# Moving jobs, state products, one convolution chunk and two weight transfers in a fused linear-attention and FP4 feed-forward layer

## The diff under test

The slots of the jobs are spaced a little wider, so that seven of them (64 to 70) and not four (67 to 70) fall in the last group, at units 168, 171, 173, 176, 180, 183 and 186 of 192, where before they stood at 169, 173, 179 and 185. The state product follows four units behind the last v unit of its tile instead of two. The last of the eight convolution chunks of the first stage is computed behind the units, on ScalarE and on GpSimd, instead of behind unit 22 of the last group. The last transposed load of `wdT_q` is issued in the first tile, behind the one before it, instead of in the second. The last column load of `wp` (from 768) is issued in the second tile.

```diff
--- before.py
+++ after.py
@@ -122,9 +122,9 @@
     last_group = (NG - 1) * UPG
     for n in range(LEAD, NSLOT):
 
-        pos = (n - LEAD) * (last_group + UPG // 2) // (NSLOT - LEAD)
+        pos = (n - LEAD) * (last_group + 20) // (NSLOT - LEAD)
         if pos > last_group:
-            pos = last_group + (pos - last_group) * 2 - 1
+            pos = last_group + (pos - last_group) * 22 // 20
         unit_slots.setdefault(pos, []).append(n)
 
     def job_h(j, s):
@@ -158,7 +158,7 @@
 
     def states_after(u):
 
-        return [i for i in range(max(0, 4 * (u // UPG) - 1), 4 * (u // UPG) + 4) if last_of["v", i] + 2 == u]
+        return [i for i in range(max(0, 4 * (u // UPG) - 1), 4 * (u // UPG) + 4) if last_of["v", i] + 4 == u]
 
 
     order = []
@@ -589,8 +589,6 @@
             for j in range(NT + 1):
                 if j:
                     turn_h(j - 1, 2)
-                if j == 1:
-                    turn_wd(20)
                 if j < NT:
                     load_loc(j)
                     turn_h(j, 0)
@@ -620,6 +618,7 @@
                     y.sig(e.dma_start_transpose(out=xam[:], in_=att[:]), s_tat)
                     if j == 0:
                         turn_wd(18)
+                        turn_wd(20)
                     q = CLEAD + 2 * j + 1
                     if q < NC:
                         store_loc(q)
@@ -979,8 +978,10 @@
                         sums(i0 + (0, 2, 9, 11).index(l))
                     if l in (5, 6, 14, 15):
                         norm(i0 + (5, 6, 14, 15).index(l))
-                elif l % 3 == 1:
+                elif l % 3 == 1 and l < 22:
                     conv_products(a, l // 3)
+
+            conv_products(a, CLEAD - 1)
 
 
             def silu(j, hf):
@@ -1108,8 +1109,9 @@
                     stats(2 * (g_ + 1) + (l == 12))
                 for n in unit_slots.get(u, []):
                     slot(n)
-                if g_ == NG - 1 and l % 3 == 1:
+                if g_ == NG - 1 and l % 3 == 1 and l < 22:
                     conv_sums(g, l // 3)
+            conv_sums(g, CLEAD - 1)
 
 
             for k in range(NQ):
@@ -1134,6 +1136,8 @@
                         job_out(g, nx, D)
                     n = job_h(j, 1)
                     job_product(g, n, yv(n)[:], D)
+                    if j == 1:
+                        load_cols(wp, wpT_d, 768, 256, s_wp)
                     if CLEAD + 2 * j < NC:
                         conv_sums(g, CLEAD + 2 * j)
                     if j == 0:
@@ -1153,8 +1157,7 @@
                     n = job_h(j, 2)
                     job_product(g, n, yv(n)[:, 0:SEGS[2][1]], SEGS[2][1])
                     if j == 0:
-                        for k in (2, 3):
-                            load_cols(wp, wpT_d, 256 * k, 256, s_wp)
+                        load_cols(wp, wpT_d, 512, 256, s_wp)
                     if CLEAD + 2 * j + 1 < NC:
                         conv_sums(g, CLEAD + 2 * j + 1)
```

## The program it belongs to

```python
q = elu(xn @ Wq.T) + 1;  k = elu(xn @ Wk.T) + 1;  v = xn @ Wv.T
kv_state = einsum('bhnd,bhne->bhde', k, v);  k_state = k.sum(axis=2)
attn = einsum('bhnd,bhde->bhne', q, kv_state) / max(q . k_state, 1e-6)
local = 3-tap convolution of xn along the sequence, per channel
s = (attn + local) @ Wp.T + bp
```

```python
h = silu(fq(xn) @ fq(w_gate).T) * (fq(xn) @ fq(w_up).T)     # width 2816
g = silu(fq(h) @ fq(w_down).T)
out = x + s * g
```

## Where the time went without the edit

| | |
|---|---|
| time, median of 3 runs | 1647.02 us (1645.49 to 1648.96) |
| the profiled execution's own time | 1645.99 us |
| its span, slowest core | 1644.4 us |
| spans of the 8 cores | 1636.1 to 1644.4 us |
| PE busy | 1470.0 us (89%) |
| VectorE (DVE) busy | 1158.3 us (70%) |
| GpSimd (POOL) busy | 1003.2 us (61%) |
| ScalarE (ACT) busy | 734.7 us (45%) |

### One profiled run, no edit

The page is one execution under the profiler, slowest core; times in us unless marked ns, Lnnn a source line. Parts: engine busy times, 40 slices in busy tenths (PEclk is TensorE's granted clock), DMA queues, the critical chain, the costliest instruction groups (busy, mean ns, idle before and its releaser), DMA issues.

```text
span 1644.4 us, 26466 instructions; the slowest of 8 cores (1636.1 to 1644.4 us)
## 1 busy us (share of the span) xinstructions
PE 1470.0 (89%) x7488; PEld 692.3 (42%) x7488; DVE 1158.3 (70%) x1852; ACT 734.7 (45%) x1210; POOL 1003.2 (61%) x675
## 2 busy tenths in 40 slices
PE   1588888887877769999999999999999999999997
PEld 0233333333333324544454445444544454444443
DVE  1487877787884456777777777677777777777764
ACT  3356556656565524434443444334434443343221
POOL 3456655666665456766676667666765676566443
PEclk9799998999999989999999999999999999999999
DMA  9986687797883794454445444554454445444431
GB/s 187 220 231 182 194 215 178 203 208 191 207 198 108 151 154 93 107 117 92 95 102 117 98 94 102 109 105 91 105 106 109 89 100 111 112 89 95 85 77 51
DMA packets 410609, 217.02 MB, mean 132 GB/s; under 512 B 341344, under 2 KB 387424, under 8 KB 410464
## 3 DMA queue, kind: packets, MB, share of 16 engines
q1 hardware_dynamic: 388736, 198.55, 53.0%
q0 software_dynamic: 12512, 8.39, 3.9%
q10 hardware_dynamic: 9216, 8.39, 1.7%
HBM read 110.15 MB, written 47.97 MB: 96 GB/s over the span
## 4 chain that ended last, share of the span: by engine, by line
PE 63%; DVE 9%; issue 8%; DMA 6%; POOL 5%; ACT 4%; SPq 2%; ACTq 0%; DVEq 0%; POOLq 0%
PE psGU L718 36%; PE psD L694 18%; PE psGU L746 7%; DVE Y L358 3%; POOL O L384 3%; DVE Y L360 2%; DVE bscale L340 2%; DMA W<-wd 2%; DMA X<-x 2%; ACT expo L961 1%; SPq L450 1%; ACT xqf L908 1%; PE psGU L772 1%; PE psGU L748 1%; ACT xnb L917 1%
## 5 line engine op out<-in xcount | busy, mean ns | idle before, releaser
L384 POOL TENSOR_TENSOR O<-Y,bscale 128x768 bf16<-128x768 f32 (+1 forms) x196 | 367.8, 1877 | 289.1 <-DVE Y L360 289.1
L376 ACT ACTIVATE psC<-Y 128x512 f32<-128x512 f32 (+1 forms) x392 | 219.0, 575 | 496.2 <-POOL Y L367 334.1
L367 POOL TENSOR_TENSOR Y<-Y,brs 128x1024 f32<-128x1024 f32 (+1 forms) x127 | 237.0, 1866 | 239.3 <-DVE brs L351 235.3
L718 PE MATMUL psGU<-wgT_q,xqf 128*128 128x512 bf16 (+1 forms) x1536 | 337.2, 363 | 10.0 <-ACT v_tm L955 7.3
L694 PE MATMUL psD<-wdT_q,hqfm 128*128 128x512 bf16 x1408 | 327.6, 381 | 9.9 <-DMA wdT_q<-wdq_d 8.8
L718 PE MATMUL psGU<-wuT_q,xqf 128*128 128x512 bf16 (+1 forms) x1536 | 335.7, 361 | 0.0
L360 DVE SCALAR_TENSOR_TENSOR Y<-psC,Y 128x512 f32<-128x512 f32 (+1 forms) x392 | 260.6, 665 | 41.6 <-DVE Y L358 0.9
L358 DVE SCALAR_TENSOR_TENSOR Y<-psC,Y 128x512 f32<-128x512 f32 (+1 forms) x392 | 257.6, 657 | 44.6 <-ACT psC L376 40.6
L718 PEld LDWEIGHTS psGU<-wgT_q,xqf 128*128 128x128 bf16 x1536 | 149.1, 98 | 164.6 <-issue 12.8
L718 PEld LDWEIGHTS psGU<-wuT_q,xqf 128*128 128x128 bf16 x1536 | 150.4, 98 | 154.4 <-issue 0.8
L694 PEld LDWEIGHTS psD<-wdT_q,hqfm 128*128 128x128 bf16 x1408 | 135.6, 98 | 164.2 <-issue 14.6
(11 more groups left out here) (70 smaller groups left out, 1317.7 us busy)
## 6 DMA issues: line engine op xcount, KB each, us to landing
X<-x SPq DMA_DIRECT2D x63, 512.0 KB, 4.8
out<-X SPq DMA_DIRECT2D x32, 512.0 KB, 2.7
W<-wg SPq DMA_DIRECT2D x22, 512.0 KB, 5.6
W<-wu SPq DMA_DIRECT2D x22, 512.0 KB, 5.4
xhc<-xnfm_d SPq DMA_DIRECT2D x64, 128.5 KB, 2.8
W<-wd SPq DMA_DIRECT2D x16, 512.0 KB, 6.4
xnfm_d<-xnfm SPq DMA_DIRECT2D x8, 1024.0 KB, 6.5
qfm_d<-qst ACTq DMA_DIRECT2D x64, 128.0 KB, 3.5
```

The costliest lines, as they stand in the source:

```text
L367: g.sig(g.e.tensor_tensor(yv(n)[:, 0:width].rearrange("p (b k) -> p b k", k=16), src.rearrange("p (b k) -> p b k", k=16), brs[:, n % 2, 0: ...
L376: a.sig(a.e.activation(c[:, 0:w], yv(n)[:, lo:lo + w], AF.Abs, scale=SHIFT), s_abs)
L384: g.sig(g.e.tensor_tensor(O[:, n % 3, 0:width].rearrange("p (b k) -> p b k", k=16), yv(n)[:, 0:width].rearrange("p (b k) -> p b k", k=16), ...
L718: ins = e.matmul(psGU[:, 2 * pr + k, 0:cw], xqfm[j % 2][:, kc, :], w[:, kc, c0:c0 + cw], start=(kc == 0), stop=(kc == KC - 1))
```

## On the chip

Change in run time: -0.42%.

The changed kernel takes 1641.27 us (median of 5 runs, 1640.64 to 1641.83) where the kernel before takes 1648.51 us beside it: ratio 0.9958, 95% interval 0.9947 to 0.9969, so about 7 us (0.42%) faster. The profiled execution spans 1639.7 us on its slowest core (1644.4 before). Some executions, of the kernel before too, ran with a lower granted clock on the cores of one die or both and took up to 13% longer; the ratios leave them out, so that the one with the `wp` load and the down turn put back rests on two executions of seven.

A forecast was written before the change was run, and what follows sets the result against it. The prediction took the first stage to advance at the pace of VectorE's in-order queue of jobs and units, neither TensorE nor VectorE being full. Its terms, 11 - 4 + 3 = 10 us less, gave 1637 us, range 1627 to 1649 us.

The forecast's parts named there:

- Three full jobs fewer in the first seven groups give 11 us: First stage: three jobs move to the last group, 11.4 us of VectorE, 14 us at 80% share, 11 us taken as gained.
- The later state products help in that: First stage: the later state products were included in the 11 us gain, with no number of their own.
- The last group gives back 4 us, the moved chunk returns 3 us: End of first stage: queued chunk loads and more GpSimd work cost 4 us; a shorter wait for ScalarE's last value tile returns 3.
- The early down turn removes 8.8 us: Second stage, first tile: issuing the down turn early removes TensorE's 8.8 us wait for wdT_q.
- The second-stage moves sum to 0: Second stage, first tile: the late fourth wp load lets the projection start at about 619 us, as before (618.75 us); counted 0.

## Afterwards

### Why the prediction was right, and where it missed

The forecast was 1637 us, with 1627 to 1649 us as its range, and faster; the kernel took 1641.27 us, about 7 us less than before. The main cause of the gain is the wider spacing of the weight jobs: with it alone the kernel took 0.9943 of the time before (9.4 us less). The main cause of its smallness is the late fourth load of `wp`: with that load alone put back the changed kernel took 0.9906 of the time before instead of 0.9958, 8.6 us less. The forecast came near in part by luck: the job's price left out a part of the job, and a zero stood where the second stage lost at least 5.5 us.

**Three full jobs fewer in the first seven groups give 11 us.** Right in direction and near in size. The prediction took 3.8 us of VectorE's work for each job, at its 80% share 14 us in all, and then cut that to the 11 us that TensorE is idle in 60 us. Groups 1 to 6 fell from 365.0 to 351.0 us, 14.0 us or 4.7 us for each job, and these groups are six times as long as that window, so the cut had no ground. Nor is the match of 4.75 us forecast and 4.7 us measured for a job a proof. The 3.8 us left out two instructions of every job, here from the timeline of VectorE in the kernel before:

```profile
342.56 0.19 DVE L347 TENSOR_SCALAR bscale<-bscale 128x64 f32<-128x64 f32 x1
342.85 0.55 DVE L351 RECIPROCAL brs<-bscale 128x64 f32<-128x64 f32 x1
```

With them a job is about 4.5 us of VectorE, at the same share 5.7 us, and three are 17 us, more than was measured. From the start of the projections to the last group the gain is 12.3 us, as 1.7 us are lost ahead of group 1; why was not tried. The prediction's reading that the stage goes by the pace of jobs and units through VectorE fits, but it is argued and not shown: GpSimd's two products of a job are 3.8 us as well (1.88 us each), and no run took one engine's part alone out of the jobs. TensorE and VectorE are busy 48.41 and 47.04 us of 60 after, 48.99 and 47.99 us before, so the mix did not get denser, only shorter. The Trainium skill, page "PSUM — Partial Sum Buffer", section "Engine vs sequencer instructions", says that the queues of ScalarE, VectorE and GpSimd are strict first in, first out; the trace agrees as far as it goes, as VectorE sat idle for 7.42 us before it added `xam` in the first tile of the second stage and did nothing that stood behind the addition.

**The later state products help in that.** Wrong, though no number of the sum hung on it alone. Alone they gave a ratio of 1.0005, and together with the spacing 0.9942 against 0.9943. With the spacing and the moved chunk the later state products made TensorE's 17.0 us of waits before the state products turn into 15.8 us more of waits before the next units: the thing waited for, mostly VectorE's k tile, was no earlier.

**The last group gives back 4 us, the moved chunk returns 3 us.** Right. The spacing alone lengthened the last group from 68.2 to 73.1 us, by 4.9 us; with the chunk behind the units it took 69.6 us, 3.5 us less. What was missed is that the shorter wait also keeps the clock: with the chunk in its old place TensorE waited 5.70 us, and its first two groups of matmuls took 3.57 and 2.85 us; with a wait of 1.84 us they took 1.89 us each. That is 2.6 us more on these cores. On every core of the four kernels with the chunk in its old place these sixteen matmuls took 4.7 to 6.6 us, and on every core of the four with it moved 3.5 to 3.6 us; it shows in the mean of the cores as 65.8 against 64.0 to 64.6 us from the second stage's start to the first projection. In all the chunk's move took the ratio from 0.9943 to 0.9917 with the state products as before, some 4 us, and from 0.9942 to 0.9896 with the later ones, some 7.5 us; the 3 us counted are less than either.

**The early down turn removes 8.8 us.** Wrong. With the fourth `wp` load in the first tile and the turn moved early, the same down product waited 7.98 us for the transposed h tile instead of 8.79 us for wdT_q, because both hang behind GpSimd's 13 us at that load. With that load in the first tile the kernel took 0.9906 of the time before with the early turn and 0.9896 without it, which is no gain; with the load late the turn was not tried alone. In the changed kernel, with the load late, the down product still waited 3.81 us for the h tile. Two causes ended that wait within a microsecond of each other, and the list of waits named only the last.

**The second-stage moves sum to 0.** This is the step that failed. The late `wp` load was set at about 619 us on the old scale, where the projection already began at 618.75 us: 66 us after the stage's start at 552.6 us. It began 70.0 us after it on the profiled core (540.3 to 610.3 us). GpSimd's product ahead of the load began 62.1 us into the stage, and the load took 5.57 us to land, less than the 6.9 us taken; the error lies ahead of it. TensorE's gate and up halves were done 53.9 us into the stage, and the prediction allowed some 6 us from there to the load's issue, a figure read from no trace; it was 10.1 us. By the chain of the trace VectorE's queue was itself late: it had to add `xam`, whose transposed load waited behind a down turn that took 9.25 us to issue and then took 7.58 us, with the DMA share at 1.38 to 1.42. That down turn is not the moved one, and no run took it away. And the right thing to compare with was not the old 65.9 us but what the tile can do with the load in its old place: 64.1 us, against 69.5 us.

**What is lost behind the tile.** The forecast had nothing there; it is 2.9 us (1021.1 against 1018.2 us). After the 7.00 us wait for `wp` TensorE ran at the lower clock: eight matmuls took 3.57 us instead of 1.89 us, and the first tile's distance to the next was 34.7 us on that core where every steady tile takes 33.04 us. In the mean of the 8 cores that distance is 35.0 us against 33.1 us before, 1.9 us more. The remaining 1.0 us lies nearly whole in the last output projection, and nothing shows that the change caused it. TensorE waits 2.6 us there in both kernels, and on the profiled cores the first of its two halves then took, before the change and after it:

```profile
1629.90 1.89 PE L746 MATMUL psGU<-wp,xam 128*128 128x512 bf16 x8 [2.61 <-DVE xam L853]
```

```profile
1623.50 3.03 PE L745 MATMUL psGU<-wp,xam 128*128 128x512 bf16 x8 [2.63 <-DVE xam L852]
```

The granted clock was 1.00 behind the first of these waits (1629 to 1633 us) and 0.64 behind the second (1623 to 1627 us). The slower projection, 1.4 to 1.7 us longer for both halves, stood on two of the eight cores before and on six after, and with the `wp` load put back on two. In the first tile, the window from 610 to 615 us of the changed kernel has a granted clock of 0.63, with TensorE at 0.00 us busy in the 5 us before it. The Trainium skill, page "TensorE: Matmul & The Clock Gate", section "What's actually happening", has TensorE at 1.2 GHz after idling and at 2.4 GHz when busy; the 3.57 and 1.89 us agree.

The sum by terms, forecast and measured: first seven groups -11 and -12.3; last group +4 - 3 = +1 and +1.2; first tile 0 and +3.6; behind it 0 and +2.9. The measured terms give -4.6 us in the profiled executions, and the repeated runs about -7 us; the profiled execution of the kernel before took 1645.99 us, 2.5 us less than the median of its runs.

### What to carry to other kernels

Where engines in two roles share one in-order queue, price moved work by the pace of that queue in its stage (busy time over its share), count every instruction of the work, and put it where the queue has idle time. Take the price as an upper bound: it gives 5.7 us for each job here, and 4.7 us were measured. A load moved behind another engine's work starts when that work's whole chain ends, so add up the chain and not only its last link, and look for a second cause right behind a wait before counting the wait as gained. A wait of TensorE such as the 5.7 and 7.0 us here costs more than its length, as the matmuls behind it run at the lower clock; behind waits of 1.8 us they did not, and behind waits of 2.6 us they did on some cores and not on others.

### What the runs showed of the hardware

- The fourth load of `wp` (512 KB, float32 to bfloat16, issued by GpSimd) held GpSimd for 10.9 to 13.6 us when it stood in the first tile behind the other three, in all seven kernels that have it there. Issued 36 us after the first it went out at once behind the product. GpSimd does no other work in that time. Which resource is full was not tried.
- The transposed load of `xam` held the sync engine's queue for 4.05 us in the first tile, with a DMA share of 1.38, and for 1.22 us in the second, with 0.00; one of the transposed loads of `wdT_q` held it for 2.71 us with a share of 1.07 and another for 9.25 us with 1.42. The loads behind it wait as long.
- In the second stage one projection follows the other by 33.04 us from the second tile to the thirtieth, on all 8 cores, before and after the change, but for one of 33.43 us on one core: whatever is won or lost ahead of the second tile reaches the last projection one to one.
